# A perceiver layer with a routed feed-forward: 2304 instead of 2560 routed slots, two loops written out, large tiles placed at multiples of 128 bytes

## The chip, the cores and the metric

The kernel runs on one core of a Trainium2 chip. The metric is the device time in microseconds (us) of one launch; lower is better. The engines are TensorE (PE), VectorE (DVE), ScalarE (ACT), GpSimd (POOL) and SyncE (SP), which only issues DMAs here. SBUF is the on-chip memory of 128 partitions, PSUM the one that TensorE writes.

## The reference

The input x has 64 batches of 32 rows of 512 numbers: 2048 tokens. Each of three blocks is added to x, and each reads a layer norm of x:

```
x = x + cross_attention(layernorm(x), ctx, ...)        # 16 heads of 32, 257 keys per batch, rotary positions
x = x + differential_attention(layernorm(x), ...)      # 8 heads of 2 x 128, inside each batch of 32 rows
x = x + ffn(layernorm(x), ...)
```

The change is mostly in the feed-forward:

```
top1   = argmax(softmax(xf @ gate_w.T))                        # each token goes to one of 2 experts
masked = xf[None] * one_hot(top1).T[:, :, None]                # for the other expert its row is zero
h      = relu(einsum('end,edh->enh', masked, w1) + b1)         # 512 -> 2048
out    = (einsum('enh,ehd->end', h, w2) + b2).sum(experts)     # 2048 -> 512
shared = relu(xf @ sw1 + sb1) @ sw2 + sb2
return out + shared
```

A token's row is zero for the expert that it does not take, and that expert then adds relu(b1) @ w2 + b2, the same row for every token. All is fp32.

## The kernel before

Every large product is done as three passes: each fp32 operand is split into a high part (ACT rounds it to the matmul's type) and a low part (the difference, made on DVE or POOL), and `three_pass` (L73) adds hi x hi, hi x lo and lo x hi into one PSUM tile. A product over 512 inputs is 4 x 3 = 12 matmuls. In `pe.matmul(out, a, b)` a is the stationary operand (128 columns) and b the moving one (up to 512 columns); the trace names the moving one first.

The program runs in four stretches. `block_a` makes the norm and the queries, `block_b` runs over pairs of batches (a hardware loop that the change leaves alone), `block_c` is the differential attention, `block_d` the feed-forward.

**block_c.** A stage is one head (8) on one group of 512 rows (4). On PE it projects stage n and does the attention and the output of stage n-1. The order is written by hand per engine in `stages` (L865): the first stage, then a hardware loop (`eng.Fori`) over 7 heads whose body is stages 1, 2 and 3 of a head and stage 0 of the next, then the last three stages. Stages have no barrier; semaphores with counts worked out from the loop's register order them.

**block_d.** First a norm over the four groups. SP loads the gate, biases and the shared expert's first chunk of w1 and w2 (L1413 to L1417) and then stores each normed group to a DRAM tensor `xn_rows` (L1420) as it comes. `xn` has two buffers, so DVE waits for the store of group g-1 before it computes group g+1 (L1498). Then `shared_ffn` does the shared expert's first chunk of 512 hidden units. Beside its first group DVE works out from the counts which slot each token gets (L1643 to L1670): first the tokens of expert 0, then, from the last slot down, those of expert 1, in 5 groups of 512 slots. POOL scatters the rows to `xn_slots` by indirect DMA, and in the end scatters some rows into slots that nobody takes (L1572), so that these hold numbers. Each slot group belongs to one expert, which is data.

Then the routed part: 5 slot groups of 512 x 4 chunks of 512 hidden units = 20 steps. In a step (L1801) PE waits for w1's low part, makes 4 hidden tiles of 128 x 512 (`hid.product`, 48 matmuls), and then the output of the step before (`output`, 4 tiles of 128 rows, 48 matmuls), for which it waits for w2's low part:

```
pe.wait_ge(w1.lo_ready, n + 2)
for m in range(HT):
    hid.product(pe, n, m, w1, lambda k: (xs[0][:, k, :], xs[1][:, k, :]), first)
if not first:
    output(n - 1, g if c else g - 1, (c - 1) % C, ...)
```

A hidden tile goes from PSUM through relu (DVE, L1212) to a high part (ACT, L1217) and a low part (POOL, L1221). The weights of the next chunk are gathered by POOL with an indirect DMA into one raw tile for w1 and one for w2; ACT makes the high part (L1181), DVE the low part (L1185), 2048 columns each. There is one hi and one lo tile for each, so w1 for step n+1 is split behind the last hidden copy of step n, and w2 for step n-1's output behind the first hidden copy of step n. On DVE the relus of tiles 2 and 3 stand behind w2's split. In the last chunk of a group PE also turns the next group's rows into `xs` (L1782, L1755, L1823). At the first chunk of a group DVE evacuates the group before (L1834) and adds the idle expert's row; SP stores it and loads the group after next into the same tile `rows_now`. The steps stand in a hardware loop of four steps (`rotated`, L1230), so the index of a gather, the bias row and the expert flag are first copied to small tiles by DVE from a place that the loop's register gives (L1828, L1832, L1836), and POOL waits for these copies.

Last, `shared_ffn` does the other three chunks of the shared expert, while POOL fetches each token's routed row (L1907) and DVE adds it.

**Tiles.** `sbuf_tensor` puts each tile behind the one before, at the next multiple of 32 bytes in the partition; scopes give their space back at their end. x_res is the first tile, at a multiple of 128.

Of the kernel before, what the change touches and what calls it, by code (L numbers as in the profile page):

```python
# [29 lines left out]
P = 128  # L30
# [27 lines left out]
SLOTS = SLOT_GROUPS * GROUP  # L58
SHARED0 = 2 * CHUNKS_PER_EXPERT
SLOT_CONST_COLS = [(0, TILES), (TILES, 2 * TILES), (2 * TILES, 2 * TILES + SLOT_GROUPS),  # L60
                   (2 * TILES + SLOT_GROUPS, 2 * TILES + SLOT_GROUPS + CHUNKS_PER_EXPERT)]
# [6 lines left out]
def f32(ap):  # L68

    return ap.bitcast(F32)  # L70

# [641 lines left out]
def block_c(nc, sb, pb, sem, io, x, ident, xt_hi, xt_lo):  # L713
# [39 lines left out]
    with ExitStack() as part:  # L753
        def psb(name, shape, dt=F32):
            return part.enter_context(nc.sbuf_tensor(name, shape, dt))
# [109 lines left out]
    def stages(eng, stage):  # L865

        stage(0, 0, first=True)
        with eng.Fori(0, HEADS - 1) as h:
            for g in range(1, GROUPS):
                stage(h, g)  # L870
            stage(h + 1, 0)
        for g in range(1, GROUPS):
            stage(HEADS - 1, g, final=True)

    with nc.Block() as block:
        @block.sync
        def _(sp):
            with sp.Fori(0, HEADS - 1) as h:
# [309 lines left out]
class Hidden:  # L1188
# [12 lines left out]
    def product(self, pe, n, m, w1, xt, first):  # L1201
# [3 lines left out]
        three_pass(pe, self.ps[m % 2][:, :], [((w1.hi[:, k, cols], w1.lo[:, k, cols]), xt(k)) for k in range(KT)])\  # L1205
            .then_inc(self.done, 1)

    def vector_relu(self, dve, n, m, bias, first):
# [3 lines left out]
        dve.tensor_scalar(self.relu[m % 2][:, :], self.ps[m % 2][:, :], bias[:, m:m + 1], 0.0, ALU.add, ALU.max)\  # L1212
            .then_inc(self.relu_ready, 1)

    def scalar_hi(self, act, n, m, i):
        act.wait_ge(self.relu_ready, HT * n + m + 1)
        act.activation(self.split[i][0][:, m, :], self.relu[m % 2][:, :], ACT.Copy).then_inc(self.hi_ready, 1)  # L1217

    def pool_lo(self, gp, n, m, i):
        gp.wait_ge(self.hi_ready, HT * n + m + 1)  # L1220
        gp.tensor_tensor(self.split[i][1][:, m, :], self.relu[m % 2][:, :], f32(self.split[i][0][:, m, :]), ALU.subtract)\  # L1221
# [138 lines left out]
def block_d(nc, sb, pb, sem, io, x, ident, xt_hi, xt_lo):  # L1360
# [16 lines left out]
    free_f = sb("free_f", [P, GT])  # L1377
    free_slots = sb("free_slots", [P, GT], U32)
# [13 lines left out]
    slots_v = io["xn_slots"].rearrange("(t p) d -> p t d", p=P)  # L1392
    out_slots_v = io["out_slots"].rearrange("(t p) d -> p t d", p=P)


    with ExitStack() as part:
        def psb(name, shape, dt=F32):
            return part.enter_context(nc.sbuf_tensor(name, shape, dt))
# [11 lines left out]
        with nc.Block() as block:  # L1410
            @block.sync
            def _(sp):
# [4 lines left out]
                w2.load(sp, io["w2"], SHARED0)  # L1417
                for g in range(GROUPS):
# [87 lines left out]
    with ExitStack() as part:  # L1506
        def psb(name, shape, dt=F32):
            return part.enter_context(nc.sbuf_tensor(name, shape, dt))
# [10 lines left out]
        slot_f = psb("slot_f", [P, TILES])  # L1519
        rank = psb("rank", [P, TILES + 1])  # L1520
# [18 lines left out]
        def sync_beside(sp, point, o_added, credit):  # L1539
# [8 lines left out]
            sp.wait_ge(scattered, 16 * (TILES + GT))  # L1548
            sp.dma_start(rows_now[:, :, :], slots_v[:, 0:GT, :]).then_inc(rows_loaded, 16)

        def pool_beside(gp, point, o_added, credit):
# [10 lines left out]
            if point in range(GROUPS):  # L1562
                gp.wait_ge(dispatch_loaded, 16 * (point + 1))
# [34 lines left out]
        def vector_beside(dve, point, o_added, credit):  # L1598
# [44 lines left out]
            if point == 0:  # L1643
                own_step = own_slots
                token, above, least, w_base = (consts[:, a:b] for a, b in SLOT_CONST_COLS)
# [3 lines left out]
                dve.tensor_tensor(is_second[:, :, 0], rank[:, TILES:TILES + 1].broadcast_to([P, SLOT_GROUPS]), least, ALU.is_ge)  # L1649
                chained(dve.tensor_tensor(slot_f[:, :], second[:, :], above, ALU.mult))  # L1650
                dve.tensor_scalar(is_second[:, :, 1], is_second[:, :, 0], -1.0, 1.0, ALU.mult, ALU.add)
                chained(dve.tensor_tensor(slot_f[:, :], slot_f[:, :], token, ALU.add))
                chained(dve.tensor_tensor(slot_f[:, :], slot_f[:, :], rank[:, 0:TILES], ALU.subtract))
                dve.tensor_scalar(free_f[:, :], token[:, 0:GT], rank[:, TILES:TILES + 1], float(TOKENS), ALU.subtract, ALU.add)
                chained(dve.tensor_copy(slots[:, :], slot_f[:, :]))
                dve.tensor_copy(free_slots[:, :], free_f[:, :])
# [23 lines left out]
    with ExitStack() as part:  # L1680
        def psb(name, shape, dt=F32):
            return part.enter_context(nc.sbuf_tensor(name, shape, dt))
# [8 lines left out]
        b1_now = [psb(f"r_b1_now{i}", [P, HT]) for i in range(2)]  # L1691
        index_now = [psb(f"index_now{i}", [P, 1], U32) for i in range(2)]
        expert_now = psb("expert_now", [P, 2])
# [5 lines left out]
        b1_ready = sem("r_b1_ready")  # L1699
        index_ready = [sem(f"index_ready{i}") for i in range(2)]  # L1700
        o_done = sem("r_o_done")
        o_read = sem("r_o_read")
        READ_CREDIT = GT
        idle_chain = sem("idle_chain")
        out_stored = sem("out_stored")
        gather_turn = sem("gather_turn")
        last_but_one = sem("last_but_one")

        with nc.Block() as block:
            @block.sync  # L1710
            def _(sp):
                def store(g):
                    sp.wait_ge(idle_chain, g * 2 + 2)
                    sp.dma_start(out_slots_v[:, bass.ds(g * GT, GT), :], rows_now[:, :, :]).then_inc(out_stored, 16)
# [340 lines left out]
```

## Time and profile before

| | us |
|---|---|
| median of 3 runs (2874.89 to 2878.32) | 2877.03 |
| the profiled execution | 2880.28 |
| its span, first to last instruction | 2878.3 |
| PE busy | 2685.0 |
| DVE busy | 1227.8 |
| ACT busy | 857.9 |
| POOL busy | 842.5 |

The mean granted clock of TensorE over the span is 0.963 of full speed. In the rows below, "busy" of a matmul is from its start to a modelled end, so matmuls overlap and the distance of two starts is what one costs. A row of the chain or the timeline starts with the time in us from the span's start and the duration in us; [x.xx <- Y] is the idle time before it and what ended it. "issue" is time in which the engine waited for nothing that the profile shows.

### The profile page before, as it was taken

The page shows a single profiled execution, that of the slowest core. Times are in us where ns is not written, and L with a number is a line of the kernel's source. Part 1 is how long each engine was busy: PE and PEld are TensorE (multiplying, and loading weights), DVE is VectorE, ACT ScalarE, POOL GpSimd, SP SyncE. Part 2 cuts the span into 40 slices and gives each one's busy share as a digit, 9 for nine tenths or more (in the row PEclk, how much of TensorE's full clock was granted, in tenths as well). Part 3 has the DMA queues.
Part 4 walks back from the last instruction along what each step waited for, and adds up shares of the span by engine and source line. Part 5 has one row for each costly group of instructions (what it writes and reads, how often), then busy time and mean ns, then how long its engine had stood idle before and what let it go on. Part 6 is the DMA issues. An engine that isn't in the chain of part 4 may idle for free. (4 is left out here: it accounts for less than half of the span.)

```text
span 2878.3 us, 51566 instructions
## 1 busy us (share of the span) xinstructions
PE 2685.0 (93%) x21176; PEld 2150.5 (75%) x21176; DVE 1227.8 (43%) x2263; ACT 857.9 (30%) x1811; POOL 842.5 (29%) x573
## 2 busy tenths in 40 slices
PE   4899999999999966999999999985989999998999
PEld 3777777777777745888888888873767787777887
DVE  5355555555555544233222232236533444432333
ACT  2143333333333323333333333322112222221110
POOL 3634343434343400101101110103533333323222
PEclk9899999999999977999999999997989999999999
DMA  4211111111111010000000000003532333222002
GB/s 167 77 34 34 49 33 49 33 49 33 49 33 49 20 59 30 23 9 31 23 9 31 23 28 12 1 1 132 192 128 94 125 117 117 102 88 74 29 0 88
DMA packets 71289, 163.65 MB, mean 57 GB/s; under 512 B 21632, under 2 KB 22144, under 8 KB 64000
## 3 DMA queue, kind: packets, MB, share of 16 engines
q1 hardware_dynamic: 61440, 106.23, 11.1%
q0 software_dynamic: 9728, 55.58, 5.6%
q8 instruction: 103, 1.69, 0.2%
q14 instruction: 18, 0.15, 0.0%
HBM read 138.73 MB, written 23.07 MB: 56 GB/s over the span
## 5 line engine op out<-in xcount | busy, mean ns | idle before, releaser
L443 POOL TENSOR_TENSOR sin_b<-sin_b,sin_k 128x512 f32<-128x512 f32 x128 | 199.0, 1555 | 526.0 <-DVE sin_b L636 526.0
L891 POOL TENSOR_TENSOR c_rms_inv<-c_mean_sq,neg_half 128x4 f32<-128x4 f32 x32 | 32.3, 1010 | 757.8 <-DVE c_mean_sq L1093 757.8
L77 PE MATMUL proj_c<-x_t_hi,w_qk_hi 128*128 128x512 f32 x512 | 209.2, 409 | 18.6 <-issue 11.7
L77 PE MATMUL proj_b<-ctx_hi,wk_hi 128*128 128x512 f32 x512 | 211.2, 413 | 9.9 <-DVE ctx_lo L621 9.9
L77 PE MATMUL proj_b<-wv_hi,ctx_hi 128*128 128x512 f32 x512 | 212.4, 415 | 0.0
L919 ACT ACTIVATE qk<-proj_c 128x512 f32<-128x512 f32 x128 | 76.6, 598 | 433.0 <-PE proj_c L77 433.0
L77 PE MATMUL proj_c<-x_t_lo,w_qk_hi 128*128 128x512 f32 x512 | 202.3, 395 | 0.0
L77 PE MATMUL proj_c<-x_t_hi,w_qk_lo 128*128 128x512 f32 x512 | 201.8, 394 | 0.0
L77 PE MATMUL proj_b<-ctx_hi,wk_lo 128*128 128x512 f32 x512 | 201.3, 393 | 0.0
L77 PE MATMUL proj_b<-ctx_lo,wk_hi 128*128 128x512 f32 x512 | 200.5, 392 | 0.0
L77 PE MATMUL proj_b<-wv_hi,ctx_lo 128*128 128x512 f32 x512 | 200.4, 391 | 0.0
L77 PE MATMUL proj_b<-wv_lo,ctx_hi 128*128 128x512 f32 x512 | 199.8, 390 | 0.0
L1221 POOL TENSOR_TENSOR r_hidden_lo<-r_relu,r_hidden_hi 128x512 fp32r<-128x512 f32 x80 | 129.8, 1623 | 231.0 <-ACT r_hidden_hi L1217 230.3
L472 ACT ACTIVATE probs<-scores_b,neg_max 128x257 f32<-128x257 f32 x256 | 118.0, 474 | 203.6 <-DVE neg_max L647 203.6
L436 POOL TENSOR_TENSOR ctx_lo<-ctx_raw,ctx_hi 128x512 fp32r<-128x512 f32 x124 | 175.0, 1442 | 5.8 <-ACT ctx_hi L467 5.8
L1128 DVE SCALAR_TENSOR_TENSOR x_res<-proj_c,c_rms_inv,x_res 128x512 f32<-128x512 f32 x128 | 96.1, 751 | 172.5 <-PE proj_c L77 172.5
L462 ACT ACTIVATE values<-proj_b 128x512 f32<-128x512 f32 x128 | 76.5, 598 | 289.2 <-PE proj_b L77 289.2
L1104 DVE TENSOR_TENSOR out_t_lo<-turned_c,out_t_hi 128x512 fp32r<-128x512 f32 x64 | 44.3, 692 | 256.8 <-ACT out_t_hi L935 256.8
L633 DVE TENSOR_TENSOR cos_b<-proj_b,cos_k 128x512 f32<-128x512 f32 x128 | 88.6, 692 | 151.2 <-PE proj_b L77 151.2
L77 PE MATMUL proj_c<-w_v_hi,x_t_hi 128*128 128x256 f32 x512 | 150.4, 294 | 0.0
L77 PE MATMUL proj_c<-w_v_lo,x_t_hi 128*128 128x256 f32 x512 | 144.5, 282 | 0.0
L77 PE MATMUL proj_c<-w_v_hi,x_t_lo 128*128 128x256 f32 x512 | 144.3, 282 | 0.0
(251 smaller groups left out, 6576.5 us busy)
## 6 DMA issues: line engine op xcount, KB each, us to landing
ctx_raw<-in_ctx_main_dram SPq DMA_DIRECT2D x32, 1024.0 KB, 5.6
w_qk_raw<-in_w_qk_dram SPq DMA_DIRECT2D x8, 1024.0 KB, 4.8
w_raw<-in_w_dram SPq DMA_DIRECT2D x8, 1024.0 KB, 4.8
idle_w<-in_w_dram SPq DMA_DIRECT2D x32, 256.0 KB, 3.6
rows_now<-xn_slots_dram SPq DMA_DIRECT2D x5, 1024.0 KB, 5.7
out_slots_dram<-rows_now SPq DMA_DIRECT2D x5, 1024.0 KB, 4.3
x_res<-in_x_dram SPq DMA_DIRECT2D x4, 1024.0 KB, 12.4
queries_dram<-queries SPq DMA_DIRECT2D x16, 256.0 KB, 2.0
```

Of the source, the lines that this page charges most:

```text
L77: mm = pe.matmul(out, a, b, start=start and n == 0, stop=stop and n == len(passes) - 1)
L436: gp.tensor_tensor(ctx_lo[par][:, k, :], ctx_raw[par][:, k, :], f32(ctx_hi[par][:, k, :]), ALU.subtract)\
L443: gp.tensor_tensor(part, part, sin_k[:, 0:TKM].unsqueeze(1).broadcast_to([P, 2, TKM]), ALU.mult)\
L462: act.activation(values[par][:, m, :], proj[m % 2][:, :], ACT.Copy).then_inc(v_ready, 1)
L472: ins = act.activation(probs[b][:, r, :], scores[:, r, 0:TK], ACT.Exp, bias=neg_max[:, b, r:r + 1], scale=X_SCALE, accum_out=row_sum[:, b, ...
L633: dve.tensor_tensor(cos_part[t % 2][:, :].rearrange("p (b k) -> p b k", k=TKM), proj[t % 2][:, :].rearrange("p (b k) -> p b k", k=TKM), co ...
L891: gp.tensor_tensor(rms_inv[:, :], mean_sq[:, :], neg_half[:, :], ALU.pow).then_inc(rms_ready, 1)
L919: act.activation(dst, proj[m % 2][:, :], ACT.Copy).then_inc(proj_read, 1)
L1104: dve.tensor_tensor(out_t[1][:, f, :], turned[:, :, :].rearrange("p a q -> p (a q)"), f32(out_t[0][:, f, :]), ALU.subtract).then_inc(out_l ...
L1128: dve.scalar_tensor_tensor(x[:, g * GT + s, :], proj[s % 2][:, :], rms_inv[:, s:s + 1], x[:, g * GT + s, :], ALU.mult, ALU.add).then_inc(x ...
L1221: gp.tensor_tensor(self.split[i][1][:, m, :], self.relu[m % 2][:, :], f32(self.split[i][0][:, m, :]), ALU.subtract)\
```

## The change

It has four parts.

- Slots: 2304 instead of 2560, in 4 groups of 512 and one of 256. Each group still belongs to one expert. Tokens of either expert fill that expert's full groups, and the overflow of one of them goes to the half group. The rank arithmetic on DVE gets longer. In the half group hidden tiles have 256 columns, there are two output tiles per step and two tiles to turn, load, evacuate and store; the weights stay whole.
- The scatter of rows into free slots goes. In its place SP copies x from DRAM to `xn_slots` ahead of the norm's stores, and POOL waits for that before its first scatter.
- The loop over heads of `block_c` and that over routed steps are written out on every engine, and the small copies of index, bias and flag go: POOL waits for the weight's split itself and reads `w_index`.
- Every tile of 2 KB or more in a partition gets, by a gap ahead of it, a start at a multiple of 128 bytes. This holds for all blocks.

```diff
-SLOTS = SLOT_GROUPS * GROUP
+SLOT_TILES = [GT] * GROUPS + [GT // 2]
+SLOTS = sum(SLOT_TILES) * P
...
+LINE = 128
+LARGE = 2048
+
+
+def placed(nc, stack, name, shape, dt=F32):
+
+    base = -(-nc.sbuf_base // 32) * 32
+    if 4 * math.prod(shape[1:]) >= LARGE and base % LINE:
+        stack.enter_context(nc.sbuf_tensor(name + "_gap", [P, (LINE - base % LINE) // 4], F32))
+    return stack.enter_context(nc.sbuf_tensor(name, shape, dt))
...
             def sb(name, shape, dt=F32):
-                return stack.enter_context(nc.sbuf_tensor(name, shape, dt))
+                return placed(nc, stack, name, shape, dt)
...
     def stages(eng, stage):
 
-        stage(0, 0, first=True)
-        with eng.Fori(0, HEADS - 1) as h:
-            for g in range(1, GROUPS):
-                stage(h, g)
-            stage(h + 1, 0)
-        for g in range(1, GROUPS):
-            stage(HEADS - 1, g, final=True)
+        for h in range(HEADS):
+            for g in range(GROUPS):
+                stage(h, g, first=h == 0 and g == 0, final=h == HEADS - 1)
...
-    def product(self, pe, n, m, w1, xt, first):
+    def product(self, pe, n, m, w1, xt, first, width=GROUP):
...
-        three_pass(pe, self.ps[m % 2][:, :], [((w1.hi[:, k, cols], w1.lo[:, k, cols]), xt(k)) for k in range(KT)])\
+        three_pass(pe, self.ps[m % 2][:, 0:width], [((w1.hi[:, k, cols], w1.lo[:, k, cols]), xt(k)) for k in range(KT)])\
             .then_inc(self.done, 1)
...
                 w1.load(sp, io["w1"], SHARED0)
                 w2.load(sp, io["w2"], SHARED0)
+                sp.dma_start(io["xn_slots"][0:TOKENS, :], io["x"]).then_inc(slots_filled, 16)
+                sp.dma_start(io["xn_slots"][TOKENS:SLOTS, :], io["x"][0:SLOTS - TOKENS, :]).then_inc(slots_filled, 16)
                 for g in range(GROUPS):
                     sp.wait_ge(norm.xn_ready, g + 1)
...
-            sp.wait_ge(scattered, 16 * (TILES + GT))
+            sp.wait_ge(scattered, 16 * TILES)
...
             if point in range(GROUPS):
+                if point == 0:
+                    gp.wait_ge(slots_filled, 16 * 2)
                 gp.wait_ge(dispatch_loaded, 16 * (point + 1))
...
-                else:
-                    for s in range(GT):
-                        gp.indirect_dma_start(io["xn_slots"], bass.IndirectOffsetOnAxis(free_slots[:, s:s + 1], 0), rows_now[:, s, :], None)\
-                            .then_inc(scattered, 16)
...
+                chained(dve.tensor_reduce(second_rows[:, :], is_second[:, 0:GROUPS, 0], AX.X, ALU.add))
+                chained(dve.tensor_scalar(second_rows[:, :], second_rows[:, :], float(GROUP), None, ALU.mult))
...
+                chained(dve.tensor_scalar(late[:, :], slot_f[:, :], first_rows[:, :], second_rows[:, :], ALU.is_ge, ALU.mult))
...
-                def stage(g, c, first=False, final=False):
-                    n = g * C + c
+                def stage(g, c, n, width):
                     for m in range(HT):
-                        hid.pool_lo(gp, n, m, c % 2)
+                        hid.pool_lo(gp, n, m, c % 2, width)
                         if m == 1:
-                            gp.wait_ge(index_ready[1], n + 1)
-                            gp.sem_inc(gather_turn, 1)
-                            w2.gather(gp, io["w2"], index_now[1][:, :])
...
+                            gp.wait_ge(w2.lo_ready, n + 1)
+                            w2.gather(gp, io["w2"], w_index[:, g, c:c + 1])
+                    if n + 2 < STAGES:
+                        gp.wait_ge(w1.lo_ready, n + 3)
+                        later = following(*following(g, c))
+                        w1.gather(gp, io["w1"], w_index[:, later[0], later[1]:later[1] + 1])
...
-                def output(n, g, c, turning=False, mark=False):
+                def output(n, g, c):
                     pe.wait_ge(w2.lo_ready, n + 2)
                     pe.wait_ge(hid.lo_ready, HT * n + HT)
+                    turning = c == C - 2 and g + 1 < SLOT_GROUPS
+                    tiles = SLOT_TILES[g]
```

## Rows read from the trace of the kernel before

**Rows 1.** The page, part 1: busy us (share of the span) xinstructions.

```profile
PE 2685.0 (93%) x21176; PEld 2150.5 (75%) x21176; DVE 1227.8 (43%) x2263; ACT 857.9 (30%) x1811; POOL 842.5 (29%) x573
```

**Rows 2.** The chain that ended last, in time order: start us, us, what.

```profile
2486.31 11.20 PE r_hid_ps L77 x48
...
2564.71 11.22 PE r_out_ps L77 x48
2575.95 1.92 ACT w_hi L1181
2577.96 2.30 DVE w_lo L1185
2580.31 14.07 PE r_out_ps L77 x48
...
2597.94 5.03 DMA out_slots_dram<-rows_now
...
2637.47 10.89 PE s_hid_ps L77 x48
2648.35 11.19 PE s_out_ps L77 x48
```

**Rows 3.** Waits of PE, 1040 to 1945 us: total us, times, longest.

```profile
PE proj_c L77 <- issue: 11.7, 6, 2.1
```

**Rows 4.** Timeline of PE in block_c: first matmul of four stages.

```profile
1186.41 0.40 PE L77 MATMUL proj_c<-x_t_hi,w_qk_hi 128*128 128x512 f32 x1
...
1288.33 0.40 PE L77 MATMUL proj_c<-x_t_hi,w_qk_hi 128*128 128x512 f32 x1
...
1313.24 0.40 PE L77 MATMUL proj_c<-x_t_hi,w_qk_hi 128*128 128x512 f32 x1
...
1900.19 0.40 PE L77 MATMUL proj_c<-x_t_hi,w_qk_hi 128*128 128x512 f32 x1
```

**Rows 5.** Timeline of PE in block_c: 16 matmuls apart, and 24 apart.

```profile
1199.93 0.28 PE L77 MATMUL proj_c<-w_v_lo,x_t_hi 128*128 128x256 f32 x1
...
1201.84 0.28 PE L77 MATMUL proj_c<-w_v_hi,x_t_lo 128*128 128x256 f32 x1
...
1205.71 0.39 PE L77 MATMUL proj_c<-w_o_hi,out_t_hi 128*128 128x512 f32 x1
...
1211.31 0.40 PE L77 MATMUL proj_c<-x_t_hi,w_qk_hi 128*128 128x512 f32 x1
```

**Rows 6.** Groups by line, 1040 to 1945 us: busy us, mean ns, idle before.

```profile
L1099 DVE TENSOR_TENSOR c_above<-scores_c,c_neg_max 128x256 f32<-128x256 f32 x32 | 13.6, 424 | 1.1
```

**Rows 7.** DMA issues: size each, median us to landing.

```profile
xn_rows_dram<-n_xn SPq DMA_DIRECT2D x4, 1024.0 KB, 4.2
...
w_raw<-in_w_dram,index_now POOLq DMA_INDIRECT x38, 5.5
```

**Rows 8.** Groups by line, whole span: busy us, mean ns, idle before.

```profile
L77 PE MATMUL proj_c<-x_t_hi,w_qk_lo 128*128 128x512 f32 x512 | 201.8, 394 | 0.0
L77 PE MATMUL proj_b<-ctx_hi,wk_lo 128*128 128x512 f32 x512 | 201.3, 393 | 0.0
```

**Rows 9.** DMA queues, 1340 to 1442 us: packets, MB, share of 16 engines.

```profile
q8 instruction: 9, 0.15, 0.6%
```

**Rows 10.** Timeline of SP's queue: the first store of a normed group.

```profile
1954.37 0.38 SPq L1420 DMA_DIRECT2D xn_rows_dram<-n_xn  x1
```

**Rows 11.** Timeline of DVE: the statistics of group 2 begin.

```profile
1971.94 0.68 DVE L120 BATCH_NORM_STATS2 n_stats<-x_res 128x6 f32<-128x512 f32 x1
```

**Rows 12.** Windows: busy us by engine, then PE clock, DMA share, GB/s.

```profile
1950.00:1955.00 5.00, 0.60 (x3) 0.60 (x4) 3.07 (x8) 2.74 (x4) 2.52 (x2) 0.50 0.88 359
```

**Rows 13.** Timeline of DVE: two chained steps of the ranks.

```profile
2020.98 0.17 DVE L1652 TENSOR_TENSOR slot_f<-slot_f,d_consts 128x16 f32<-128x16 f32 x1
2021.18 0.17 DVE L1653 TENSOR_TENSOR slot_f<-slot_f,rank 128x16 f32<-128x16 f32 x1
```

**Rows 14.** Timeline of PE: the wait for the relu behind the ranks.

```profile
2024.79 0.50 PE L77 MATMUL s_hid_ps<-x_t_hi,w_hi 128*128 128x512 f32 x1 [1.97 <-DVE s_relu L1212]
```

**Rows 15.** Windows, one head of block_c: columns as in rows 12.

```profile
1340.00:1442.00 102.00, 99.86 (x896) 83.48 (x896) 30.16 (x64) 34.19 (x76) 11.01 (x6) 1.00 0.07 22
```

More of the change, by code:

```diff
@@ L877, in _ @@
         def _(sp):
-            with sp.Fori(0, HEADS - 1) as h:
+            for h in range(HEADS - 1):
                 sp.wait_ge(w_lo["qk"], h + 1)
@@ L1698, in block_d, with stages, following @@
         xs_lo_ready = sem("xs_lo_ready")
-        b1_ready = sem("r_b1_ready")
-        index_ready = [sem(f"index_ready{i}") for i in range(2)]
         o_done = sem("r_o_done")
         o_read = sem("r_o_read")
-        READ_CREDIT = GT
         idle_chain = sem("idle_chain")
         out_stored = sem("out_stored")
-        gather_turn = sem("gather_turn")
         last_but_one = sem("last_but_one")
+        def stages(stage):
+            for g in range(SLOT_GROUPS):
+                for c in range(C):
+                    stage(g, c, g * C + c, SLOT_TILES[g] * P)
+        def following(g, c):
+            return (g, c + 1) if c + 1 < C else (g + 1, 0)
         with nc.Block() as block:
@@ L1777, in _, with turn @@
             def _(pe):
-                def turn(g, s, first=False):
-                    if not first or s:
+                def turn(g, s):
+                    if g or s:
                         pe.wait_ge(xs_lo_ready, g * GT + s)
@@ L1797, in output, with stage @@
                             mm.then_inc(o_done, 1)
-                    if mark:
+                    if n == STAGES - 2:
                         mm.then_inc(last_but_one, 1)
-                def stage(g, c, first=False, final=False):
-                    n = g * C + c
+                def stage(g, c, n, width):
                     pe.wait_ge(w1.lo_ready, n + 2)
                     if c == 0:
-                        pe.wait_ge(xs_lo_ready, g * GT + GT)
+                        pe.wait_ge(xs_lo_ready, g * GT + SLOT_TILES[g])
                     for m in range(HT):
-                        hid.product(pe, n, m, w1, lambda k: (xs[0][:, k, :], xs[1][:, k, :]), first)
-                    if not first:
-                        output(n - 1, g if c else g - 1, (c - 1) % C, turning=c == C - 1 and not final,
-                               mark=c == C - 1 and final)
+                        hid.product(pe, n, m, w1, lambda k: (xs[0][:, k, 0:width], xs[1][:, k, 0:width]), n == 0, width)
+                    if n > 0:
+                        output(n - 1, g if c else g - 1, (c - 1) % C)
                 pe.wait_ge(rows_loaded, 16)
                 for s in range(GT):
-                    turn(0, s, first=True)
-                rotated(pe, SLOT_GROUPS, C, stage)
+                    turn(0, s)
+                stages(stage)
                 output(STAGES - 1, SLOT_GROUPS - 1, C - 1)
@@ L1842, in evacuate @@
                                                  ALU.mult, ALU.add).then_inc(o_read, 1)
-                    dve.wait_ge(o_read, g * GT + GT + READ_CREDIT)
-                    for s in range(GT):
-                        ins = dve.scalar_tensor_tensor(rows_now[:, s, :], idle[0][:, :], expert_now[:, 0:1], rows_now[:, s, :],
+                    dve.wait_ge(o_read, g * GT + tiles)
+                    for s in range(tiles):
+                        ins = dve.scalar_tensor_tensor(rows_now[:, s, :], idle[0][:, :], is_second[:, g, 0:1], rows_now[:, s, :],
@@ L1846, in evacuate, with stage @@
                                                        ALU.mult, ALU.add)
                     ins.then_inc(idle_chain, 1)
[L1849 to L1851 removed]
+                def stage(g, c, n, width):
                     for m in range(HT):
[L1853 to L1859 removed]
+                        hid.vector_relu(dve, n, m, b1_slots[:, g, c, :], n == 0, width)
+                        if m == 1 and n > 0:
+                            w2.split_lo(dve, n)
+                    turning = c == C - 1 and g + 1 < SLOT_GROUPS
@@ L1862, in stage @@
                     w1.split_lo(dve, n + 2)
-                    dve.wait_ge(w1.lo_ready, n + 3)
-                    if not (final and c >= C - 2):
-                        index(0, g + (c + 2) // C, (c + 2) % C)
-                    if not (final and c == C - 1):
-                        biases(n + 1, g + (c + 1) // C, (c + 1) % C)
                     if turning:
-                        slots_lo(g + 1, range(1, GT))
-                    if c == 0 and not first:
+                        slots_lo(g + 1, range(1, SLOT_TILES[g + 1]))
+                    if c == 0 and g > 0:
                         evacuate(g - 1)
-                dve.sem_inc(o_read, READ_CREDIT)
-                biases(0, 0, 0)
                 slots_lo(0, range(GT))
-                rotated(dve, SLOT_GROUPS, C, stage)
+                stages(stage)
                 w2.split_lo(dve, STAGES)
```

122 lines of the change are left out of this document (52 added, 70 removed).

## The prediction

> **What bounds the kernel now.** I read the page first: TensorE (PE) is busy for 93% of the span [rows 1]. Then the chain of waits in order of time, which from the routed steps on is nearly all PE: a routed step is 48 hidden and 48 output matmuls of 11.20 us each, and the other engines come up only at the last step's end [rows 2]. So a term counts if it takes matmuls off PE, makes them closer together, or removes a PE wait. PE's waits in the head loop come next [rows 3], then the timeline for the spacing of stages and of matmuls [rows 4, 5]. Busy times of one matmul (about 400 ns) overlap; I use distances between starts.
>
> **The half group.** Before, the fifth slot group costs four full steps, a wait for the last w2 split, an output and the evacuation: 2486.31 to the store at 2597.94, 111.6 us [rows 2]. After, its products have 256 columns. The nearest 256-column matmuls stand 1.91/16 = 0.119 us apart [rows 5], so a step's products take 48 x 0.119 = 5.7 us and its two output tiles 24 x 0.227 = 5.4 us (0.227 below). The weight splits keep their size: ACT 1.9 us, DVE 2.3 us [rows 2]. They were covered by 11.2 us of products and 11.2 us of outputs, and that cover is halved, so w2 and w1 are late next. For a half-width relu or hidden copy I take 0.45 us, an estimate from a 128x256 DVE operation at 0.42 us [rows 6]. A step then goes: first product ends at 1.4, relu and copy to 2.4, w2 hi to 4.3, w2 lo to 6.6 (products ended at 5.7); outputs 6.6 to 12.1. Relu 2 and 3 stand behind w2 lo on DVE and end at 7.5, the copy at 8.0, w1 hi 9.9, w1 lo 12.2. So step two to four take about 12.2 us, not 11.1. Step two takes 14.3: DVE is first held some 3.5 us by the evacuation of group 3, as it is now under longer products, and w2 lo then ends at 8.7. Step one still has four full output tiles: 6.6 + 10.9 = 17.5. The weight gathers land 5.5 us after issue [rows 7]; issued by POOL at 12.2 they are wanted 7.9 later, which hides them by about 1.4 us. The end: wait 4.4 us [rows 2], output 5.4 plus the 2.9 that this output takes longer than the others now (14.07 against 11.20 [rows 2]), evacuation of two tiles instead of four 2.2 (estimated) instead of 3.6. Sum 17.5 + 14.3 + 12.2 + 12.1 + 4.4 + 8.3 + 2.2 = 71.0: **-40.6 us**. The store of half the size lands sooner, and POOL's row fetch, on which the next block's hidden tiles wait, follows: 1.3 of its 5.0 us [rows 2], **-1.3**.
>
> **Placement.** I added up the allocations in order. x_t, w1, w2, w_qk, w_v and w_o start at a multiple of 128 already; xs and all hidden tiles at 96 beyond one, out_t at 32, block b's ctx, wk and wv at 64. In one and the same stretch 48 matmuls on x_t and w1 take 10.89 us (227 ns each), 48 on hidden tiles and w2 11.19 us (233) [rows 2]; routed ones, with xs or hidden, 11.20 us. With out_t, 24 take 5.60 us, 233 ns each [rows 5]. So the slow spacing goes with a stationary or moving tile at 32 or 96, by 6.4 ns. Block b's, at 64, are as long as block c's at 0 (393 and 394 ns busy [rows 8]): I take nothing there; the bounds are 0 and 3072 x 2.5 = 7.7 us, if the steps of 230 ns and more among them vanish too. Counted: routed groups 0 to 3, 768 + 720 (the last 48 are in the term above); shared outputs 768; w_o 768; each by 6.4 ns: 9.5 + 4.9 + 4.9. Block a's queries and block b's output, 384 matmuls, partly beside waits: 1.5. **-20.8**; bounds 0 and -28.
> The Trainium skill (SBUF — State Buffer, Specifications) puts the penalty at 16-byte lines. Every tile starts at a multiple of 32, on such a line already; by that rule placement gives nothing, a rival below.
>
> **Loop over heads.** A stage of block c repeats every 24.91 us (1288.33 to 1313.24). 28 stages from 1186.41 to 1900.19 take 713.8 where 28 x 24.91 = 697.5 [rows 4]: 16.3 us go at the six loop ends, 11.7 of it PE idle for issue [rows 3], the rest slower matmuls just after. One head fetches nine packets of code, 0.15 MB [rows 9], so the body is read anew each time and the branch waits for it. Stages 28 to 31, written out behind the loop, have no such gap, and within the body nine packets are fetched without one. **-16.3**; bounds 0 (the stalls move to other places) and -16.3. The routed loop shows no gap for issue: 0. The index, bias and expert copies that go are DVE work beside PE: 0. Two of them stand in the chain before each group's second transposed tile (0.25 us four times), but PE arrives sooner by as much.
>
> **What it adds.** Two copies DRAM to DRAM of 2304 rows, 4.7 MB, go onto SP's queue ahead of the four stores of xn_rows. SP doesn't wait, but their data goes first. The first store is issued at 1954.37, now landing 4.2 us later [rows 7, 10], and VectorE waits for it before group 2's statistics at 1971.94 [rows 11]. No row shows a DRAM-to-DRAM copy. At 359 GB/s with engines 0.88 busy [rows 12] the copy would take 11.6 us at full share, and if reading and writing count separately 26. From 1955, when the loads end, the store lands at 1971 to 1985: a stall of 0 to 13 us. I take **+4**, nearer to the first, the only pace that a row shows. POOL waits for the copy only in the first shared block, 40 us later: 0. The ranks get six more chained VectorE steps of 0.20 us [rows 13], before the relu that PE awaits at 2024.79 [rows 14]: **+1.3** (0 to 2.5, if POOL's later scatters delay the next group too). Four scatters of free slots go from POOL after the last group, where nothing waits: 0.
>
> **Sum.** -40.6 - 1.3 - 20.8 - 16.3 + 4.0 + 1.3 = -73.7 us. The profiled execution took 2880.3 (span 2878.3 and 2.0 around it), 3.3 above the median of 2877.0; taken off the median: **2803 us**.
>
> **Rivals.**
> (a) Placement gives nothing: the 6.4 ns belong to something else, such as tiles freshly written. That is for it; that x_t, xs and w_o differ, the latter with an old moving tile, is against. 20.8 and about 1 in the half group return: 2825.
> (b) The copy takes 26 us or more and holds the norm by 13: 9 more, 2812.
> (c) The clock falls to 1.2 GHz in the half group, because its steps wait. The 14.07 us output behind a wait of 4.4 us is for it; that 256-column matmuls run at a granted clock of 1.00 in a stretch with a loop end [rows 15] against. Then three steps with products at 213 ns and outputs at 427 ns: (48 x 0.094 + 24 x 0.2) x 3 = 28: 2831. The Trainium skill (TensorE: Matmul & The Clock Gate, Why this matters for your kernels) advises padding to 512 against this.
> (d) Block b's tiles at 64 gain as well: 7.7 less, 2795.
> (e) Slower: written-out code starves PE. Block c has 8 x 9 packets, and a branch waits about 2 us for one [rows 3, 9]. If every packet stalled so, 72 x 2 = 144 us; from (73.7 - 16.3)/72 = 0.8 us a packet on, the loss exceeds the other gains. At 2 us: 2877 - 73.7 + 16.3 + 144 = 2964. Against it: packets inside the body come without gaps.
> That the change doesn't do what it says is no case of its own: the sizes are constants of the code.
>
> **Chances.** Forecast 0.5 (own range 2796 to 2812), (a) 0.2, (b) 0.1, (c) 0.08, (d) 0.1, (e) 0.02. Range 2790 to 2829: it holds the forecast, (a), (b) and (d) with their own spread, and leaves out (c) and (e). A measurement here tells 0.2%, 6 us, from none. All but (e) are faster by more: faster 0.97, same 0.01, slower 0.02.
>
> **What would show it.** Right: 48 r_out and s_out matmuls in 10.9 us; stages of block c 24.8 us apart without "issue" waits; half steps of 12 to 14 us with PE waiting for w_lo; a wait of VectorE for xn_rows of a few us. Wrong: 11.2 us for 48 (a); granted clock 0.50 in the half group (c); PE idle for issue inside a stage (e); or a half step of over 15 us, waiting for a gather.

## The result, and the profile after

The changed kernel takes 2797.70 us (median of 4 runs, 2796.64 to 2798.96), the kernel before beside it 2876.79 (2874.89 to 2878.32): ratio 0.9724, 95% interval [0.9709, 0.9738], 79.1 us less. The forecast was 2803.0, range 2790 to 2829. The profiled execution took 2796.64 us, its span is 2794.8.

Part 1 of the page, the answer to [rows 1]: PE keeps its 93%, of a shorter span.

```profile
PE 2610.1 (93%) x21072; PEld 2114.7 (76%) x21072; DVE 1208.6 (43%) x2200; ACT 853.0 (31%) x1809; POOL 829.9 (30%) x569
```

The chain that ended last, in order of time, through the half group and into the last shared chunks, the answer to [rows 2]:

```profile
2454.65 11.19 PE r_out_ps L89 x48
...
2474.40 5.74 PE r_out_ps L89 x24
2480.14 1.68 PE r_hid_ps L89 x12
2482.85 1.81 ACT w_hi L1189
2484.68 2.30 DVE w_lo L1193
2487.03 5.74 PE r_out_ps L89 x24
...
2497.65 2.53 POOL r_hidden_lo L1229
...
2500.33 5.46 DMA w_raw<-in_w_dram,w_index
2505.87 1.92 ACT w_hi L1189
2507.81 2.30 DVE w_lo L1193
2510.16 7.35 PE r_out_ps L89 x24
...
2519.75 3.26 DMA out_slots_dram<-rows_now
...
2546.29 10.88 PE s_out_ps L89 x48
2557.17 10.88 PE s_hid_ps L89 x48
```

A half step goes, as forecast, through one product, the split of w2 on ACT and DVE, and then the output; PE waits for w2's low part in each. At the last output the chain steps to w2's gather: it lands at 2505.79, 0.4 us after the output before it has ended (2499.64 + 5.74 = 2505.38). Shared hidden tiles and outputs now take the same 10.88 us for 48.

The windows from the start of each half step, the last from the end of step four to the store (columns as in [rows 12]), show a granted clock of 1.00 in the four half steps and of 0.88 in the window with the last wait and the last output:

```profile
2447.99:2465.84 17.85, 16.94 (x99) 14.84 (x98) 8.49 (x9) 5.17 (x6) 6.61 (x6) 1.00 0.33 118
2465.84:2480.14 14.30, 11.72 (x73) 10.05 (x72) 9.72 (x11) 5.17 (x6) 5.67 (x5) 1.00 0.42 148
2480.14:2492.77 12.63, 11.71 (x73) 10.25 (x73) 6.43 (x6) 5.17 (x6) 6.62 (x6) 1.00 0.46 166
2492.77:2505.38 12.61, 11.69 (x73) 10.18 (x72) 6.43 (x6) 5.17 (x6) 5.66 (x5) 1.00 0.48 168
2505.38:2519.75 14.37, 7.33 (x24) 5.60 (x24) 5.20 (x5) 1.91 (x1) 0.00 (x0) 0.88 0.21 73
```

Where the time went, by the first matmul of each stretch in the two traces, for the fifth group by its first step in the chain (the forecast's terms are sorted into the same stretches):

| stretch | before | after | difference | forecast |
|---|---|---|---|---|
| blocks a and b | 1116.6 | 1112.7 | -3.9 | -1.5 |
| block_c | 837.8 | 816.6 | -21.2 | -21.2 |
| norm of block_d | 50.5 | 50.9 | +0.5 | +4.0 |
| first shared chunk, with the ranks | 103.5 | 101.7 | -1.8 | +0.1 |
| routed groups 0 to 3 | 377.9 | 366.0 | -12.0 | -9.5 |
| fifth group, to its store | 111.6 | 71.8 | -39.9 | -40.6 |
| store and last shared chunks | 280.4 | 275.1 | -5.3 | -5.0 |

The stretches add up to 83.5, 4.4 more than the medians: the profiled execution of before lies 3.5 above its median, that of after 1.1 below.

### The profile page after: what moved, and what is told of

The parts are those of the page before. It is cut to its first block and busy times, and to the rows that moved or that the text cites. A ratio compares the mean times of both kernels' runs of the same rounds, so it can differ in the third digit from the quotient of the medians.

```text
span 2794.8 us, 49781 instructions
## 1 busy us (share of the span) xinstructions
PE 2610.1 (93%) x21072; PEld 2114.7 (76%) x21072; DVE 1208.6 (43%) x2200; ACT 853.0 (31%) x1809; POOL 829.9 (30%) x569
## 3 DMA queue, kind: packets, MB, share of 16 engines
q1 hardware_dynamic: 61040, 109.89, 11.6%
## 5 line engine op out<-in xcount | busy, mean ns | idle before, releaser
L899 POOL TENSOR_TENSOR c_rms_inv<-c_mean_sq,neg_half 128x4 f32<-128x4 f32 x32 | 32.3, 1010 | 736.5 <-DVE c_mean_sq L1101 736.5
L1229 POOL TENSOR_TENSOR r_hidden_lo<-r_relu,r_hidden_hi 128x512 fp32r<-128x512 f32 (+1 forms) x80 | 122.0, 1530 | 220.5 <-ACT r_hidden_hi L1225 220.1
L448 POOL TENSOR_TENSOR ctx_lo<-ctx_raw,ctx_hi 128x512 fp32r<-128x512 f32 x124 | 175.0, 1442 | 5.7 <-ACT ctx_hi L479 5.7
```

What stands on the lines that cost most here:

```text
L448: gp.tensor_tensor(ctx_lo[par][:, k, :], ctx_raw[par][:, k, :], f32(ctx_hi[par][:, k, :]), ALU.subtract)\
L899: gp.tensor_tensor(rms_inv[:, :], mean_sq[:, :], neg_half[:, :], ALU.pow).then_inc(rms_ready, 1)
L1229: gp.tensor_tensor(self.split[i][1][:, m, 0:width], self.relu[m % 2][:, 0:width], f32(self.split[i][0][:, m, 0:width]), ALU.subtract)\
```

## The experiments

Each time stands beside runs of the kernel before on the same chip; "less" and "more" are between medians.

**The placement alone, in the kernel before.**

```diff
+def placed(nc, stack, name, shape, dt=F32):
...
-            return part.enter_context(nc.sbuf_tensor(name, shape, dt))
+            return placed(nc, part, name, shape, dt)
```

> The kernel before with the placement alone (every tile of 2 KB or more at a multiple of 128 bytes; five full groups, loops and scatters as before). Theory of the prediction, a matmul is 6.4 ns shorter when neither of its tiles starts at 32 or 96 beyond a multiple of 128: the prediction's 20.8 us and 2.1 more for the 336 matmuls of the fifth group that its term left out, some 23 us less than before, 48 matmuls on hidden tiles in 10.9 us instead of 11.2. Rival (a), placement gives nothing because every tile already starts at a multiple of 32: within 2 us of before, 11.2 us.

2871.80 us against 2875.41, ratio 0.9987 [0.9977, 0.9996]: 3.6 us less, not 23. The chain shows why. Every large tile starts at a multiple of 128, and yet routed products and outputs and the last shared outputs take 11.16 us, nearly the 11.20 of before; the shared hidden tiles are fast:

```profile
2138.08 11.16 PE r_out_ps L89 x48
2149.24 11.16 PE r_hid_ps L89 x48
...
2612.70 11.15 PE s_out_ps L89 x48
2623.86 10.89 PE s_hid_ps L89 x48
```

So it is not a tile's own start that decides. Adding up the allocations of both kernels: w1, w2 and x_t start at 128 modulo 256 in both. Here xs and the slow hidden tiles start at 0 modulo 256; in the changed kernel, where fewer small tiles lie ahead of them, they start at 128. The new theory: a matmul is slow unless its two tiles start at the same place modulo 256. The slow and the fast groups of the feed-forward and of block_c before fit it too (xs and hidden tiles start at 96 or 224, out_t at 32, against weights at 128).

**All tiles at 64, and all tiles at 32, in the changed kernel.**

```diff
-    if 4 * math.prod(shape[1:]) >= LARGE and base % LINE:
+    gap = (32 - base) % LINE
+    if 4 * math.prod(shape[1:]) >= LARGE and gap:
```

(64 for the other.)

> The changed kernel with every tile of 2 KB or more at 64 bytes beyond a multiple of 128 instead of at the multiple. Theory of the prediction, only 32 and 96 are slow: within 4 us of the changed kernel, 48 matmuls on x_t and w1 in 10.9 us. Rival (d), a start at 64 costs about half of the rest (2.5 ns a matmul, over some 15000 full-width matmuls): 38 us above the changed kernel, 11.0 us for the 48. Rival, only a multiple of 128 is fast: 6.4 ns each, 95 us above, 11.2 us.

> The changed kernel with every tile of 2 KB or more at 32 bytes beyond a multiple of 128. New theory, what counts is the distance between the starts of a matmul's two tiles: it is slow unless they are equal modulo 256. All tiles move by the same 32 here, so within 4 us of the changed kernel and 10.9 us for 48 matmuls everywhere. The prediction's theory, a tile that starts at 32 or 96 is slow in itself: 6.4 ns more for each of some 15000 full-width matmuls, 95 us above, 11.2 us for 48 everywhere.

2798.19 us (0.9727 [0.9711, 0.9743]) and 2796.06 us (0.9717 [0.9701, 0.9733]): neither is 2 us from the changed kernel. At 32, where the prediction's rule would make everything slow, the outputs of the last shared chunks keep their 10.88 us:

```profile
2612.54 10.88 PE s_out_ps L90 x48
```

That refutes the rule by absolute starts. All distances are unchanged in these two, as the new theory wants.

**Distances one by one, in the changed kernel.**

```diff
+TARGET = {"out_t": 128 + 256, "s0_hidden": 128 + 32, "r_hidden": 128 + 64, "xs": 128 + 256, "s1_hidden": 128 + 192}
...
+    start = [at for tiles, at in TARGET.items() if name.startswith(tiles)]
+    gap = (start[0] - base) % 512 if start else -base % LINE
```

> The changed kernel with the start of some tiles moved against the start of the weights that they meet, which is 128 modulo 512: out_t by 256, xs by 256, hidden tiles of the first shared chunk by 32, of the routed part by 64, of the last shared chunks by 192. New theory, slow unless equal modulo 256: outputs of block_c and routed hidden products stay at 227 ns, the first shared outputs, the routed outputs and the last shared outputs go to 232 ns or more; 1632 matmuls by 6, some 10 us above the changed kernel. Equal modulo 512 needed: the first two slow as well, 16 us more. The prediction's theory (32 and 96 slow, 64 free): only the 192 of the first shared chunk slow, 1 us above.

The chain, and from the timeline of PE two starts of the first shared outputs that are 15 matmuls apart and two of block_c's outputs that are 18 apart:

```profile
2120.92 11.20 PE r_out_ps L94 x48
2132.12 10.91 PE r_hid_ps L94 x48
...
2614.76 10.99 PE s_out_ps L94 x48
```

```profile
2035.78 0.40 PE L94 MATMUL s_out_ps<-w_hi,s_hidden_hi 128*128 128x512 f32 x1
...
2039.28 0.40 PE L94 MATMUL s_out_ps<-w_hi,s_hidden_hi 128*128 128x512 f32 x1
```

```profile
1200.84 0.40 PE L94 MATMUL proj_c<-w_o_hi,out_t_hi 128*128 128x512 f32 x1
...
1204.93 0.39 PE L94 MATMUL proj_c<-w_o_hi,out_t_hi 128*128 128x512 f32 x1
```

| from the weights' start to the other tile's, modulo 256 | one matmul of 512 columns, ns | from |
|---|---|---|
| 0 | 226.7 to 227.3 | 10.88/48; here 10.91/48 (xs) and 4.09/18 (out_t), both moved by 256 |
| 32 | 233.3 | 3.50/15 |
| 64 | 233.3 | 11.20/48 |
| 128 | 232.5 | 11.16/48, placement alone |
| 160 | 233.3 | 5.60/24 of [rows 5], out_t and w_o of before |
| 192 | 229.0 | 10.99/48 |
| 224 | 233.3 | 11.20/48 of [rows 2], xs and w1 of before |

Both of the prediction's readings fall: 64 is not free, and 32 is no worse than 64. The time, 2800.76 us, is 3.1 above the changed kernel and not 10; by the table the moved tiles cost 864 x 6.6 + 192 x 6.6 + 576 x 2.3 ns = 8.3 us. The stretches that they touch are 7.2 longer than the changed kernel's, and those that the edit does not touch were 4.3 shorter in this execution, 2.9 of it in the norm of block_d (on which see the last section).

**Four tiles alone moved, in the kernel before.**

```diff
+MATES = ("out_t_hi", "s0_hidden_hi0", "r_hidden_hi0", "s1_hidden_hi0")
...
+    gap = (128 - base) % 512
+    if name in MATES and gap:
```

> The kernel before with four tiles alone moved (out_t and the first hidden tile of each of the three feed-forward parts, what follows them moving along, xs too) so that they start at the same place modulo 512 as the weights that they meet. New theory: 1920 routed, 768 shared and 768 block_c output matmuls each 6 ns shorter, 21 us less than before, where the placement of all tiles at multiples of 128 gave less than 4. Rival, in the kernel before the routed loop or something else keeps these matmuls slow: under 8 us less.

2858.01 us against 2877.84, ratio 0.9935 [0.9919, 0.9952]: 19.8 us less. Four gaps, of 32 to 160 bytes, which shift those four tiles and what follows them, do in the old kernel what the placement of all large tiles did not:

```profile
2143.47 10.88 PE r_out_ps L89 x48
2154.35 10.88 PE r_hid_ps L89 x48
```

**The loop over heads written out: on all engines, and on PE alone.**

```diff
-        with eng.Fori(0, HEADS - 1) as h:
-            for g in range(1, GROUPS):
-                stage(h, g)
-            stage(h + 1, 0)
...
+        for h in range(HEADS):
+            for g in range(GROUPS):
+                stage(h, g, first=h == 0 and g == 0, final=h == HEADS - 1)
```

> The kernel before with the loop over heads of block_c written out on every engine and nothing else. Theory: the loop ends alone cost 16.3 us, so 16 us less than before, stages of block_c 24.9 us apart all the way and no wait of PE for issue. Rival, the code has to be fetched in any case and the stall only moves: within 4 us of before, with waits for issue inside the stages. Rival (e), every fetched packet stalls: slower.

> The kernel before with the loop over heads written out on PE alone; the other engines keep their loops. Theory, the 16 us at loop ends are PE waiting for its own code: the same 16 to 18 us less than before as with all engines written out. Rival, PE there waits for the loops of the other engines, or they hold it next: under 8 us less, with waits for DVE, ACT or POOL at the head ends.

2857.77 us against 2875.41 (0.9938 [0.9921, 0.9956]), 17.6 less; and with PE alone 2861.78 against 2877.84 (0.9942 [0.9926, 0.9959]), 16.1 less. The stops are PE's own, not another engine's. With PE alone written out, the first matmuls of the same two stages as in [rows 4] are 697.6 us apart, 28 x 24.91, and no wait for issue is left:

```profile
1187.64 0.40 PE L77 MATMUL proj_c<-x_t_hi,w_qk_hi 128*128 128x512 f32 x1
...
1885.21 0.40 PE L77 MATMUL proj_c<-x_t_hi,w_qk_hi 128*128 128x512 f32 x1
```

That PE waits for code there is read from the packets. Over these 28 stages the instruction queue brings 61 packets in the kernel before, 50 with PE alone written out and 50 with all engines. The kernel's other two loops, block_b's and the routed one, have no wait for issue, and the queue brings no packet between 262 and 1010 us or between 2215 and 2510: only the loop whose body is read again stops.

The Trainium skill (Runtime: NRT & Kernel Launch, Instruction fetch mechanics) describes an engine's instruction store as a first-in first-out one that is refilled in blocks of 16 KiB while the engine runs. The trace agrees: nine packets for 0.15 MB a head [rows 9], none of which costs PE a wait where no branch stands.

**The fifth group at full width, in the changed kernel.**

```diff
-SLOT_TILES = [GT] * GROUPS + [GT // 2]
+SLOT_TILES = [GT] * SLOT_GROUPS
```

> The changed kernel with its fifth slot group at full width (2560 slots, five groups of 512), all else as changed. Theory: the half group is worth 40 us, less some 2.5 because a full group is now aligned, so the time is 38 us above the changed kernel, about 2836, and the stretch from the fifth group's first step to its store takes 109 us instead of 72. Rival: the half group was worth less and the other parts more (the routed groups 0 to 3 or the tail gained from other things): under 30 us above the changed kernel.

2839.91 us, ratio to before 0.9874 [0.9857, 0.9890], 42.2 above the changed kernel. The chain, from the fifth group's first step to its store, shows 107.7 us where the half group has 71.8, with 10.88 us for 48 throughout:

```profile
2451.85 10.88 PE r_hid_ps L89 x48
...
2543.22 12.81 PE r_out_ps L89 x48
...
2559.59 5.02 DMA out_slots_dram<-rows_now
```

Of the 43.3 between the two profiled spans 36.0 lie there, 3.4 behind it (the store of twice the size and the row fetch that follows), and 3.9 in stretches that the edit does not touch. So the half group is worth 39 by the stretches, 42 by the medians.

**The DRAM copy: four times, and late.** The first makes four copies into four places, so three of them are work that the result does not need.

```diff
+                for i in range(4):
+                    base = i * SLOTS
...
-                sp.dma_start(io["xn_slots"][0:TOKENS, :], io["x"]).then_inc(slots_filled, 16)
+                    sp.dma_start(io["xn_slots"][base:base + TOKENS, :], io["x"]).then_inc(slots_filled, 16)
```

> The changed kernel with the DRAM copy of x made four times, into four places of a longer xn_slots, ahead of the norm's stores; POOL's first scatter waits for all of it. Theory from the changed kernel's trace (the copies are in flight 20 and 22 us, a store beside them lands in 5.8 us instead of 4.2, and VectorE waits 0.8 us): transfers share the engines, so all four stores land in 6 to 8 us and the norm is longer by up to 3 us. Rival (b), a store's data goes behind all of the copies': four copies last some 80 us, VectorE waits for the first store until about 2000, and the norm is some 50 us longer.

> The changed kernel with the DRAM copy issued behind the four stores of the norm instead of ahead of them. Theory, the copy as it stands costs 0.5 us: the norm 0.5 to 1 us shorter, no difference that the times can tell; the copies, issued some 50 us later, land before POOL needs them. Rival, the prediction's 4 us: 4 us less. Rival, the copy now collides with the shared chunk's loads or with the scatters: longer.

Four copies: 2839.10 us, 41.4 above the changed kernel, so my own theory fell and rival (b)'s mechanism held. The DMA issues of SP between 1928 and 1930 (the last copy) and between 1930 and 1936 (the first store), and VectorE's wait for that store:

```profile
xn_slots_dram<-in_x_dram SPq DMA_DIRECT2D x1, 60.0
```

```profile
xn_rows_dram<-n_xn SPq DMA_DIRECT2D x1, 1024.0 KB, 61.1
```

```profile
1993.15 2.47 DVE L132 BATCH_NORM_STATS2 n_stats<-x_res 128x6 f32<-128x512 f32 x4 [44.00 <-DMA xn_rows_dram<-n_xn]
```

The store, issued at 1931.98, lands at 1993.1, behind the last copy (2048 of its rows issued at 1928.43, landed at 1988.4). I had read "5.8 us" for the stores in the changed kernel, but that is a median of four. The first one alone, and VectorE's wait there:

```profile
xn_rows_dram<-n_xn SPq DMA_DIRECT2D x1, 1024.0 KB, 18.0
```

```profile
1947.38 2.48 DVE L132 BATCH_NORM_STATS2 n_stats<-x_res 128x6 f32<-128x512 f32 x4 [0.84 <-DMA xn_rows_dram<-n_xn]
```

The store lands 18.0 us after its issue, where the first of before had 4.7, and VectorE wants it after 17.2. One copy is almost exactly as long as the slack; each further one costs (44.0 - 0.8)/3 = 14.4 us. The copies themselves go behind the loads that SP issued ahead of them. The second load of weights (issued at 1921.88) and the last copy (1922.99) in the changed kernel:

```profile
w_raw<-in_w_dram SPq DMA_DIRECT2D x1, 1024.0 KB, 9.2
xn_slots_dram<-in_x_dram SPq DMA_DIRECT2D x1, 512.0 KB, 21.8
```

The load takes no longer than before (9.6 us there), and the last copy lands 13.7 us behind it, close to the 14.4 of a further copy. The Trainium skill (DMA: Bandwidth & Descriptors, Queues, rings and completion order) says that each DMA engine takes a ring's descriptors in their order; the trace agrees.

Late copy: 2797.03 us (2791.08 to 2799.93), 0.9724 [0.9711, 0.9737], the changed kernel's own ratio. VectorE's wait for the store is gone, the copies land in 18.2 and 17.4 us, and POOL does not wait for them. The 0.8 us cannot be told in the times.

**A shorter half group.** Two edits on top of the changed kernel: the w2 split of steps two to four moved ahead, and the last w2 split made in four pieces, each of which the first tile of the last output takes as it comes.

```diff
+                    if early:
+                        act.wait_ge(o_done if c == 1 else last_but_one, GT * GROUPS if c == 1 else c - 1)
+                        w2.split_hi(act, n, shared=False)
                     for m in range(HT):
                         hid.scalar_hi(act, n, m, c % 2, width)
...
-                        if m == 1 and n > 0:
+                        if m == (0 if width < GROUP and c > 0 else 1) and n > 0:
                             w2.split_lo(dve, n)
```

```diff
-                w2.split_hi(act, STAGES, shared=False)
+                act.wait_ge(w2.gathered, 16 * STAGES)
+                for m in range(HT):
+                    act.activation(w2.hi[:, m, :], w2.raw[:, m, :], ACT.Copy).then_inc(tail_hi if m + 1 < HT else w2.hi_ready, 1)
```

> The changed kernel with w2 split earlier in steps two to four of the half group: its high part ahead of the first hidden copy on ScalarE (behind a wait for the output before the last), its low part behind the first relu on VectorE instead of the second. Theory, these steps are set by the chain hidden copy, w2 hi, w2 lo, relu 2 and 3, w1 hi, w1 lo: they fall from 12.6 to about 11.5 us and PE's waits of about 1 us for w_lo in them go, 3 us in all. Rival, the weights' gathers, which then have less cover, are late instead: no gain or a loss, with waits for a DMA.

> The kernel of the early split with, besides, the last w2 split of the half group made in four pieces, each with its own high and low part, and the first tile of the last output taking each piece as it comes. Theory: PE's wait ahead of the last output falls from 4.8 us to about 1.5, 3 us less than the early split and 6 us (0.2%) less than the changed kernel. Rival, the last output then runs at the pace of the pieces or at a lower clock: no gain beyond the early split.

The early split: 2797.82 us, no gain. Steps three and four fell from 12.6 to 11.9 us, but after the wait (4.35 us) the last output took 8.61 instead of 7.35 us; the granted clock in the window from step four's end to the store is 0.78, after 1.00 in the step. With the pieces besides, the wait is 1.54 us and the clock stays at 1.00; windows of step four and of the rest up to the store, the early split first:

```profile
2491.36:2503.28 11.92, 11.49 (x73) 9.99 (x71) 6.37 (x6) 5.39 (x6) 5.40 (x5) 1.00 0.52 177
2503.28:2518.46 15.18, 8.59 (x24) 6.50 (x24) 5.20 (x5) 1.91 (x1) 0.00 (x0) 0.78 0.19 70
```

```profile
2492.45:2504.35 11.90, 11.49 (x72) 9.98 (x71) 6.37 (x6) 5.39 (x6) 5.39 (x5) 1.00 0.50 178
2504.35:2513.82 9.47, 5.69 (x24) 4.43 (x24) 5.41 (x8) 2.19 (x4) 0.00 (x0) 1.00 0.32 112
```

That kernel takes 2792.32 us (2790.80 to 2795.90), ratio to before 0.9707 [0.9693, 0.9720], 5.4 us less than the changed kernel, the best version here. Its fifth group takes 64.9 us from its first step to its store, 6.9 less.

## Why the prediction was right, and where it was not

- **Half group: right, within 2 us.** Steps of 17.85, 14.30, 12.63 and 12.61 for 17.5, 14.3, 12.2 and 12.1; wait 4.78 for 4.4; output 7.35 for 8.3; evacuation 2.24 for 2.2. The full fifth group puts the whole at 39 to 42, store and all. The gathers were hidden but for the last one of w2, which was 0.4 us late; with the 4.4 that is the 4.78. The forecast's 1.4 of cover (its own figures, 7.9 less 5.5, leave 2.4) was for the gather behind w1's split. This one goes out at 2500.33, 5.05 us before it is wanted, behind a low part on POOL that lasts 2.53 us beside VectorE's split of w2; the step's first low part, beside no such split, takes 0.74. Rival (c) is refuted by the clock of 1.00 in the steps; only the last output, behind the longest wait, ran partly at a lower clock (0.88 over its window), as the term that took over the 2.9 us of before assumed.
- **Loop over heads: right in size and cause.** 16.3 forecast, 17.6 and 16.1 measured in two forms. Rival (e) is refuted: with the loop gone PE nowhere waits for issue in block_c.
- **Placement: right in size, wrong in cause.** The step that failed is "the slow spacing goes with a stationary or moving tile at 32 or 96", and with it the free pass for 64. What decides is the distance of the two tiles modulo 256. In the kernel before both rules name the same matmuls as slow, since x_t, w1, w2, w_qk, w_v and w_o all start at 128 modulo 256 and block b's ctx, wk and wv at 192; its rows could not tell them apart, and I did not try a second rule. So the count and the 6.4 ns came out: moving the four tiles alone gives 19.8. But the edit that I credited, multiples of 128, gives 3.6 alone. That the term came out was luck: the gain came from where these multiples happen to fall once the small copies' tiles are gone. Rival (a) was the better forecast for that edit alone.
- **Rival (a)'s rule.** The Trainium skill's 16-byte lines (SBUF — State Buffer, Specifications) gave no price to any of these starts, all multiples of 32, and the run with everything at 32 agrees on single tiles; the distances cost 2 to 7 ns all the same.
- **Rival (d): its mechanism did not show.** Blocks a and b are 3.9 us shorter, not 1.5; over fourteen profiles they take 1112.6 us on average with the new starts and 1116.1 with the old. But block b's ctx, wk and wv, the rival's tiles, were already at equal starts, and its projections keep their busy times and most of their steps of 230 ns and more, which the distance does not explain either. Its output and block a's queries gained. The stretch varied by 4 us among the profiles of kernels that leave it alone, so the 2 us beyond the forecast are not settled.
- **DRAM copy: mis-sized, +4 for 0.6 to 1.0.** Its mechanism was right: the copy's data went behind the loads', and the store's behind the copy's. So was the pace: 14.4 us for a further copy lies near the 11.6 of the rows, not the 26 of rival (b). At that first pace the prediction's own stall is 0; the 4, chosen between 0 and 13, is what was too large. VectorE waits 0.84 us, and the norm is 0.6 to 1.0 longer than without the copy between profiles of the same kind (see the last section); the table's +0.5 is from a single pair.
- **Ranks: about right, where it can be read: +1.3 for some +1.2.** PE's wait for the relu behind them is 2.3 us in eight of the nine profiles with the new ranks, and 1.0 to 1.1 in four of the five with the old; the profile of before, with 1.97, is the fifth. The next wait, for x_res, grew from 2.55 to 3.86 between the two profiles, but it lies anywhere from 1.7 to 4.7 with the new ranks, so the stretch as a whole does not show the term.
- **Routed groups: 2.4 more than forecast.** 1488 matmuls at 11.20 against 10.88 us for 48 are 9.9. The rest is in shorter stops ahead of the turned tiles, 5.4 us in all for 7.3 (7.5 with the four tiles moved and the loop kept): the small copies that left this chain, which the prediction set to nothing.

The sum, -73.7, missed by 5.4, by the table's stretches: 3.5 for the copy, 2.4 each for blocks a and b and for the routed groups, 1.9 for the first shared chunk, 0.3 at the end, less 0.7 for the half group and the 4.4 by which the two profiled executions overstate the medians.

## What to carry to other kernels

Where the spacing of matmuls differs between groups, set both tiles' starts beside each other before blaming either: here equal starts modulo 256 are worth 6 ns of 233, and a gap of 32 bytes ahead of one tile can be the whole gain. Placing every tile at "a round address" hides that, and a later change of any small tile ahead can lose it again. Look at the first DMA behind a long copy by itself, not at a median of four, and compare its landing with when its reader wants it.

## What was not expected of the hardware

- The distance rule above, and that it is not even: 192 costs 2.3 ns, 32, 64, 160 and 224 cost 6.6, 128 costs 5.8. What lies behind it was not tried.
- A stop of 2 us at a loop end can cost more than itself. In the kernel before, the stage after a loop end took 24.98 us in some heads and 26.6 in others, where the others take 24.91; in one of the long ones the window right behind the loop end has a granted clock of 0.66:

```profile
1442.00:1447.00 5.00, 4.89 (x15) 3.87 (x15) 0.77 (x3) 0.26 (x1) 0.00 (x0) 0.66 0.01 3
```

  Two of six stages were long in the profile of before, four of six with the placement alone, where the other stages took 24.77. So that execution's block_c gained only 0.3 us of the 4 that its faster outputs were worth.
- The norm of block_d took 49.8 to 51.2 us in nine profiles and 47.3 to 48.0 in four (the one with four copies left aside), which moves single times by more than the copy does. Either length occurs with the copy ahead of the norm and without it. Where they part, in the kernel before and then in the kernel with only the heads written out:

```profile
1956.11 4.50 POOL L1185 TENSOR_TENSOR w_lo<-w_raw,w_hi 128x2048 fp32r<-128x2048 f32 x1 [3.42 <-ACT w_hi L1181]
1956.84 3.79 DVE L123 TENSOR_TENSOR n_mean_sum<-n_stats 128x4 f32<-128x4 f32 x1
```

```profile
1935.20 4.51 POOL L1181 TENSOR_TENSOR w_lo<-w_raw,w_hi 128x2048 fp32r<-128x2048 f32 x1 [1.83 <-ACT w_hi L1177]
1937.51 2.22 DVE L123 TENSOR_TENSOR n_mean_sum<-n_stats 128x4 f32<-128x4 f32 x1
```

  VectorE's sum over four columns, 0.17 us in the other groups, ends here only when POOL's split of the shared w1 has ended. That split starts when w1's load has landed and ACT has made the high part; the load lands 7.6 us after its issue in the first and 6.3 in the second. Some 34 us behind the first transposes the granted clock differs as well:

```profile
1988.50:1992.50 4.00, 4.00 (x14) 1.75 (x13) 1.46 (x3) 1.19 (x2) 3.51 (x1) 0.57 0.63 243
```

```profile
1969.20:1973.20 4.00, 3.32 (x21) 1.71 (x19) 1.00 (x2) 1.67 (x3) 1.97 (x1) 1.00 0.21 80
```

  The thirteen profiles agree on both: in the long norms that sum takes 3.1 to 3.8 us, in the short ones 2.2 to 2.4, and only the long ones spend a further stretch at the lower clock. What makes the load land later is open.
